# Layer products as tensor-by-scalar products, one input at a time

## The edit

VectorE makes all 16 inputs g of both layers, one instruction for each g: the 256 values u[o, f] times one scalar per partition, `zprods[:, layer, :, g, :] = u * z[g]`. A piece is now eight values of g with all outputs o, where it was half the outputs with all g. In the second layer the scalar is read from `zt` in SBUF, in the first from PSUM. ScalarE no longer copies z into PSUM and no longer multiplies six inputs; it waits for both pieces of a layer before its first sum. The four pieces stand behind the products 1, 2, 8 and 9. The code of the last tile stays.

```diff
-LAYER_AFTER = (2, 3, 8, 10)
-
-BY_SCALAR = 6
+LAYER_AFTER = (1, 2, 8, 9)
...
             def layer_product(s, i):
 
-                n = NZ * s + i
                 layer, half = i // 2, i % 2
                 if layer == 0:
                     dve.wait_ge(u_ready, s + 1)
                     dve.wait_ge(added, NG * (s + 1))
                 else:
-                    dve.wait_ge(z1_ready, s + 1)
+                    dve.wait_ge(zsummed, NZ * s + 2)
                 if s:
 
-                    dve.wait_ge(zsummed, n - NZ + 1)
-                gs = F - BY_SCALAR if layer else F
-                z = ps_z[s % 2][:, O * layer:O * layer + gs]
-                outputs = slice(HALF * half, HALF * (half + 1))
-                u = u_sb[:, s % 2, layer, outputs, :]
-                nc.vector.tensor_tensor(zprods[:, layer, outputs, 0:gs, :],
-                                        z.unsqueeze(1).unsqueeze(3).to_broadcast([P, HALF, gs, F]),
-                                        u.unsqueeze(2).to_broadcast([P, HALF, gs, F]),
-                                        ALU.mult).then_inc(zprods_ready, 1)
+                    dve.wait_ge(zsummed, NZ * (s - 1) + 2 * layer + 2)
+                for g in range(F // 2 * half, F // 2 * (half + 1)):
+                    z = zt[:, s, O + g:O + g + 1] if layer else ps_z[s % 2][:, g:g + 1]
+                    last = nc.vector.tensor_scalar(zprods[:, layer, :, g, :], u_sb[:, s % 2, layer, :, :], z, None,
+                                                   ALU.mult)
+                last.then_inc(zprods_ready, 1)
...
             def layer_sum(s, i, start=0, stop=HALF):
 
-                n = NZ * s + i
                 layer, half = i // 2, i % 2
                 if start == 0:
-                    act.wait_ge(zprods_ready, n + 1)
-                    if layer:
-                        act.wait_ge(zscaled, s + 1)
+                    act.wait_ge(zprods_ready, NZ * s + 2 * layer + 2)
...
             def keep_z(s):
 
-                act.wait_ge(zsummed, NZ * s + 2)
-                nc.scalar.activation(ps_z[s % 2][:, O:2 * O], zt[:, s, O:2 * O], ACT.Copy)
-                nc.scalar.activation(zt[:, s, 0:O], ps_z[s % 2][:, 0:O], ACT.Copy).then_inc(z1_ready, 1)
-
-            def scale_u(s):
-
-                act.wait_ge(z1_ready, s + 1)
-                for g in range(F - BY_SCALAR, F):
-                    last = nc.scalar.activation(zprods[:, 1, :, g, :], u_sb[:, s % 2, 1, :, :], ACT.Copy,
-                                                scale=zt[:, s, O + g:O + g + 1])
-                last.then_inc(zscaled, 1)
+                nc.scalar.activation(zt[:, s, 0:O], ps_z[s % 2][:, 0:O], ACT.Copy).then_inc(z0_kept, 1)
...
-                if steps:
-                    scale_u(t - 1)
...
                     pe.wait_ge(zprods_ready, NZ * (t - 1))
+                    pe.wait_ge(z0_kept, t - 1)
```

More of the change, by code:

```diff
@@ L176, in tower @@
         zsummed = sem("zsummed")
-        z1_ready = sem("z1_ready")
-        zscaled = sem("zscaled")
+        z0_kept = sem("z0_kept")
         zero_set = sem("zero_set")
```

## The program it belongs to

```python
e = jnp.stack([tbl_0[ids[:, 0]], ..., tbl_15[ids[:, 15]]], axis=1)     # 2048 x 16 x 256
xk = e
for i in range(3):
    z = jnp.einsum('bfe,bge->bfge', e, xk).reshape(B_, F_ * F_, E_)
    z = jnp.swapaxes(z, 1, 2)
    z = jnp.einsum('bcl,oc->bol', z, Ws[i]) + bs[i][None, :, None]
    z = jnp.sum(jax.nn.relu(z), axis=-1)                               # 2048 x 16
    outs.append(z)
    xk = jnp.broadcast_to(z[:, :, None], (B_, F_, E_))
h = jnp.concatenate(outs + [dense_ctx], axis=1)                        # 2048 x 64
h = jnp.maximum(h @ W_top1 + b_top1, 0.0)
h = jnp.maximum(h @ W_top2 + b_top2, 0.0)
y = h @ W_top3
```

## Where the time went without the edit

| | |
|---|---|
| median of three runs | 604.86 us (603.97 to 607.8) |
| the profiled execution | 604.74 us, its span 602.9 us |
| VectorE busy | 555.7 us, 92% |
| TensorE busy | 515.2 us, 85% |
| ScalarE busy | 495.0 us, 82% |
| GpSimd busy | 450.8 us, 75% |
| VectorE idle ahead of its crossing products, for ScalarE's copies | 17.3 us |
| VectorE idle ahead of its layer products | 5.3 us |

### One profiled run, no edit

The page is one execution under the profiler, slowest core; times in us unless marked ns, Lnnn a source line. Parts: engine busy times, 40 slices in busy tenths (PEclk is TensorE's granted clock), DMA queues, the critical chain, the costliest instruction groups (busy, mean ns, idle before and its releaser), DMA issues.

```text
span 602.9 us, 11123 instructions
## 1 busy us (share of the span) xinstructions
PE 515.2 (85%) x4120; PEld 232.6 (39%) x4120; DVE 555.7 (92%) x300; ACT 495.0 (82%) x1482; POOL 450.8 (75%) x305
## 2 busy tenths in 40 slices
PE   1698887887887988989999999998989999898976
PEld 1344333433333443434434343443434344343444
DVE  1799999999999989898999998999999999999974
ACT  1345989898989988888899788899998889999784
POOL 6778979888897979788697886979788796917100
PEclk9999999999999999989899798999999899999997
DMA  3532131221203031311303022030312213010000
GB/s 91 159 89 88 30 105 44 77 64 54 88 27 106 14 106 31 88 53 54 88 10 106 27 73 69 27 105 10 105 37 71 71 36 106 2 35 1 2 1 0
DMA packets 16081, 35.43 MB, mean 59 GB/s; under 512 B 7254, under 2 KB 7643, under 8 KB 16028
## 3 DMA queue, kind: packets, MB, share of 16 engines
q0 software_dynamic: 12288, 33.57, 19.0%
q1 hardware_dynamic: 3740, 1.15, 0.9%
HBM read 34.70 MB, written 0.01 MB: 58 GB/s over the span
## 4 chain that ended last, share of the span: by engine, by line
PE 39%; POOL 26%; ACT 18%; issue 9%; DVE 6%; DMA 1%; POOLq 0%; DVEq 0%; ACTq 0%
POOL gathered L230 15%; PE ps L589 14%; POOL inner L218 11%; ACT zprods L430 9%; PE ps L632 6%; PE ps L564 5%; PE ps L688 5%; PE ps L619 4%; DVE zprods L304 3%; PE ps L675 3%; DVE prods L285 2%; ACT relus L401 2%; PE ps L641 2%; ACT squares L384 2%; ACT xt L378 2%
## 5 line engine op out<-in xcount | busy, mean ns | idle before, releaser
L285 DVE TENSOR_TENSOR prods<-ps,xt 128x2048 f32<-128x2048 f32 x192 | 429.0, 2282 | 17.4 <-ACT xt L378 17.3
L230 POOL DMA_INDIRECT gathered<-in_tbl,idx x256 | 245.7, 960 | 78.2 <-issue 73.0
L430 ACT ACTIVATE zprods<-zprods,bias_sb 128x256 f32<-128x256 f32 x480 | 238.4, 509 | 0.0
L589 PE MATMUL ps<-prods,w_sb 128*32 128x512 f32 x1536 | 212.1, 620 | 20.2 <-DVE prods L285 20.1
L218 POOL TENSOR_TENSOR inner<-xt 128x3072 f32<-128x3072 f32 (+2 forms) x45 | 204.9, 4585 | 31.3 <-ACT xt L378 31.1
L564 PE MATMUL ps<-ident,gathered 128*128 128x128 f32 x512 | 86.3, 296 | 40.5 <-DVE prods L285 22.0
L304 DVE TENSOR_TENSOR zprods<-ps,u_sb 128x2048 f32<-128x2048 f32 (+1 forms) x60 | 112.9, 1882 | 5.3 <-ACT zt L439 5.3
L378 ACT ACTIVATE xt<-ps 128x512 f32<-128x512 f32 x128 | 75.6, 591 | 50.8 <-PE ps L564 50.8
L564 PEld LDWEIGHTS ps<-ident,gathered 128*128 128x128 f32 x512 | 59.1, 150 | 116.5 <-issue 105.0
L430 ACT ACTIVATION_READ_ACCUMULATOR zprods<-zprods,bias_sb 128x1 f32 x480 | 97.1, 202 | 0.0
L632 PEld LDWEIGHTS ps<-pick_sb,relus 128*128 128x128 f32 x544 | 67.3, 192 | 60.4 <-ACT relus L401 34.9
(11 more groups left out here) (33 smaller groups left out, 169.8 us busy)
## 6 DMA issues: line engine op xcount, KB each, us to landing
gathered<-in_tbl,idx POOLq DMA_INDIRECT x256, 2.7
wt<-in_w_top SPq DMA_DIRECT2D x1, 512.0 KB
idx<-in_ids SPq DMA_DIRECT2D x1, 128.0 KB, 2.1
zt<-in_dense SPq DMA_DIRECT2D x1, 128.0 KB, 4.3
wt<-in_w_top SPq DMA_DIRECT2D x1, 128.0 KB
ident<-in_identity SPq DMA_DIRECT2D x1, 64.0 KB, 1.9
w_sb<-in_w SPq DMA_DIRECT2D x1, 64.0 KB, 2.0
out_y<-y SPq DMA_DIRECT2D x3, 1.5 KB
```

Source lines behind the costliest of these rows:

```text
L230: pool.indirect_dma_start(out=gathered[:, t % 2, f, :], out_offset=None, in_=tables[f], in_offset=bass.IndirectOffsetOnAxis(ap=idx[:, F * ...
L285: nc.vector.tensor_tensor(piece(prods[:, (NP * t + n) % RING, :]), over_f(x_bank(g, c)[:, :]), over_g(columns(t, f, c)), ALU.mult).then_in ...
L430: last = nc.scalar.activation(z, z, ACT.Relu, bias=bias12_sb[:, o:o + 1], accum_out=zt[:, s, O + o:O + o + 1])
L589: last = nc.tensor.matmul(ps_pairs[ROWS * q:ROWS * (q + 1), :], w0_sb[:, part, c, :], prods[:, (NP * t + n) % RING, BANK * q:BANK * (q + 1 ...
```

## A guess before measuring

The prediction took VectorE, busy for 92% of the span, to bound the kernel: 605 us + 54 for its layer products - 10 for shorter waits = 649, say 650 us, with a range of 588 to 725.

## Measured

Run time went up by 35.9%.

The kernel after takes 822.03 us (median of four runs, 821.07 to 824.11) against 604.97 us before in the same comparison: a ratio of 1.3595, with a 95% interval of 1.3535 to 1.3654. It is 217 us slower.

The account below looks back on a forecast made before the run.

Parts of the forecast that it names:

- the sum: Whole kernel: 605 us before, plus 54 for VectorE's layer products over 15 tiles, minus 10 of waits, gives 649 us.
- third case: Second piece, starting about 1 us after GpSimd's three products: VectorE waits for the first, 677 us, or all three, over 700.
- 337 ns from start to start: VectorE's layer instructions of 256 elements: 337 ns each, 10.8 us a tile, 3.6 more than before.
- the other side: VectorE's layer instructions at double rate: 204 ns each, 6.5 us a tile, about 590 us; chance of over 1% faster 0.33.
- took 10 us off them: VectorE's waits for ScalarE, 23 us in all, should shrink by some 10 us.
- off the path: ScalarE: the 37.5 us of multiplications that leave it were said to be mostly not what bounds the time.

## Looking back

### Why the prediction was wrong

The direction was right: slower was forecast, with a chance of 0.61. The size was not: 650 us, with a range of 588 to 725, against 822.

**The main cause of the 217 us** is a wait of VectorE for GpSimd that shows as busy time. GpSimd makes three products in each tile, about 13.6 us in all, and the first layer's tensor-by-scalar instructions, eight to a piece and two pieces to a tile, do not get past them. A piece takes 2.22 us clear of them. In five of the 15 tiles the second piece met all three products and took up to 14.54 us; three of its instructions lasted 6.08, 4.58 and 2.42 us beside GpSimd products of 6.74, 4.56 and 2.38 us. In the other ten GpSimd began during the first piece, and the two took about 8.67 and 6.63 us. Over the kernel the first layer was busy for 234.6 us where 30 free pieces make 67: 168 us of waiting. Moving the same instructions ahead of those products cut the 234.6 to 74.2 us. Giving them two tensor inputs, with z from PSUM, left them in place, took 2.73 us for the piece, and brought the kernel to 663.9 us, 158 less.

**The step that failed was leaving this wait out of the sum.** The prediction told of it as a third case beside its sum, put the start of the second piece about 1 us behind that of GpSimd's products, and priced a wait for the first product alone at 677 us and one for all three only as "over 700". It was all three in every tile, at 168 / 15 = 11.2 us a tile. The second piece's place was right in five tiles (0.8 to 1.6 us behind); in the other ten GpSimd began 1.7 to 1.8 us into the first piece. The range should have reached there: with the 13.7 us of its own rows for the three products, the case comes to 590 + 15 x 12.7 = 780 us, and to 840 us on top of the 649 of the sum.

The Trainium skill's page "SBUF — State Buffer", section "Who interferes with whom", states that a VectorE instruction in a mode with two ports and a GpSimd instruction lock each other out for a whole instruction. The trace agrees for VectorE's side, with the 6.08 us beside 6.74 and, with GpSimd's products cut short, 1.09 us beside 1.06. No run here shows GpSimd held up: its first product had a mean of 6752 ns, against 6801 before.

**The cost of the new form when free was set too high.** The prediction took 337 ns from start to start, from two-input products. That was right for those: eight of them took 2.73 us with 415 ns each, so (2.73 - 0.415) / 7 = 331 ns. The tensor-by-scalar form took 2.18 us for eight in a stretch without GpSimd, with about 0.34 us for each, so 263 ns. A tile clear of GpSimd would have cost VectorE 32 x 263 ns = 8.4 us for its layers, against 7.2 before; so the other side, 590 us at 204 ns, did not come about either. Beside GpSimd's gathers the form costs somewhat more: with the first layer's pieces moved ahead of GpSimd's products the two layers were busy for 74.2 + 74.2 us, 35.5 more than the 68.4 + 44.5 of before, and 6.4 of that is one instruction that still met a product of GpSimd. The form itself thus cost some 29 us more than before; the sum had 54, 25 too many, and this error hid part of the other.

**VectorE's waits did not shrink, they grew.** The prediction took 10 us off them. Ahead of the layer and the crossing products they were 5.3 + 17.4 = 22.7 us before and 25.1 + 22.4 = 47.5 us after. 25.0 us of that is the second layer's first piece waiting for ScalarE's last sum of the first layer. ScalarE in its turn had stood idle 96.8 us for VectorE's pieces, since it now needs both of them. Why its sums end too late for VectorE is not shown: that the waiting for GpSimd alone makes them late does not hold, as the same wait was 26.1 us with the first layer's pieces moved ahead of GpSimd's products. TensorE's granted clock fell as well, from 0.977 to 0.832 of full speed over the kernel; it can have a part in these 24.8 us, and not in the first layer's busy time, whose long instructions end 0.1 to 0.2 us after a product of GpSimd. That the work taken from ScalarE is off the path was right: its share fell from 82% to 57% of a longer span.

**The sum closes.** First layer +166.2 us busy, second layer +25.0, waits +24.8: 216.0 of the 218.1 us by which the span grew. The second layer's part is a loss of its own: with the first layer put back and the second left changed, the kernel took 645.4 us.

### What to carry to other kernels

Before VectorE is given a tensor-by-scalar form from SBUF to SBUF, look at what GpSimd runs in the same stretch, and price the wait by GpSimd's instructions, once for each VectorE instruction until GpSimd's are used up. By that count one long instruction would meet fewer of them than many short ones; no run here has it. Price it for every place that the pieces can slip to: here GpSimd began during one piece in ten tiles and ahead of the other in five, and the wait was about the same. A mean far above the median in a group's durations, on an engine that shows no idle time, is the sign of it. Where the two must overlap, a two-input form with one input in PSUM or an earlier place took nearly all of the wait away here (the earlier place at the price of 36 us in which VectorE stood idle for TensorE's sums), and shorter GpSimd instructions half (84 of 168 us). None of them brought the kernel back to the 605 us of before; moving work off an engine that does not bound the kernel onto the one that does was a loss even where nothing blocked.

### What the runs showed of the hardware that was not expected

- One VectorE instruction gets through at the end of each GpSimd product, and the next one waits again. GpSimd's next product was on record before VectorE's next instruction, each time, so no group of 0.34 us instructions slipped through between two products. GpSimd lost next to nothing: cut short, its products of 256 elements began 0.72 to 0.74 us apart beside VectorE's piece and about 0.7 behind it.
- The wait was there although the scalar z lay in PSUM (6.08 us for an instruction whose median is 353 ns). With both the tensor and the output in SBUF, the place of the scalar made little difference: medians of 353 ns from PSUM and 341 ns from SBUF.
- GpSimd's gathers did far less than its products. Beside a run of gathers a piece of eight took 2.33 to 2.64 us, against 2.17 to 2.18 us beside none, and the gathers kept their mean of 957 ns (960 before).
- What the new form gains over the two-input form at 256 elements is 75 ns an instruction (340 against 415 ns). A halving of the time for each element would give 133 ns of the 1.04 ns x 256. The Trainium skill's "VectorE: DVE Perf Modes", section "The perf-mode tier table", gives 1227 against 2293 ns at 2048 elements; no run here has the new form at a second size, so how its time divides into a part for each element and a fixed part stays open.
